# Output-integer stage of a quantized audio tower: a new split and order of the products and maxima

### What does this kernel compute?

```python
def act_qdq(x):                      # 16-bit integers, one scale for the whole tensor
    scale = jnp.maximum(jnp.max(jnp.abs(x)) / qmax, 1e-12)
    return jnp.clip(jnp.round(x / scale), -qmax - 1.0, qmax) * scale
...
x = act_qdq(x)
up = act_qdq(x @ lpbq_dequant(w_up).T)
gate = act_qdq(x @ lpbq_dequant(w_gate).T)
sig = fixed_qdq_u16(jax.nn.sigmoid(gate))
gate = act_qdq(gate * sig)
o = act_qdq(gate * up)
return o @ lpbq_dequant(w_down).T
```

### What does the change do?

GpSimd's products move to tiles 2, 5, 7, 10, 12, 15 (six instead of five) and its `uq` to tiles 3, 5, 10, 15 (four instead of five). Each of GpSimd's operations first waits until VectorE has done a given number of products. VectorE rounds the gate of tile 0 itself and does products and maxima in runs (`O_ORDER`). ScalarE rounds three up tiles before the gate's scale is there and the rest in the order of `ACT_REST`. GpSimd's wide buffers become two pairs in turn, and the 16-bit buffers turn over the tiles that VectorE multiplies.

```diff
...
         wide = wgT[:].rearrange("p a k n -> p (a k n)").bitcast(I32)[:, 0:UW]
         wide2 = wuT[:].rearrange("p a k n -> p (a k n)").bitcast(I32)[:, 0:UW]
-        O_POOL, UQ_POOL = list(range(1, TL - 1, 3)), list(range(2, TL, 3))
+        wides = [(wide, wide2), (sq[0][:], sq[1][:])]
+        O_POOL, UQ_POOL, G2_DVE = [2, 5, 7, 10, 12, 15], [3, 5, 10, 15], [0]
+        POOL_ORDER = [("uq", 3, 0), ("uq", 5, 0), ("o", 2, 2), ("o", 5, 5), ("o", 7, 5), ("uq", 10, 5), ("o", 10, 8),
+                      ("o", 12, 8), ("uq", 15, 8), ("o", 15, 10)]
+        ACT_FIRST = [("uq", 0), ("uq", 1), ("uq", 2)]
+        ACT_REST = [("g2", 1), ("g2", 2), ("g2", 3), ("uq", 4), ("g2", 4), ("uq", 6), ("g2", 6), ("g2", 5), ("uq", 7),
+                    ("g2", 7), ("uq", 8), ("g2", 8), ("uq", 9), ("g2", 9), ("uq", 11), ("g2", 11), ("g2", 10),
+                    ("uq", 12), ("g2", 12), ("uq", 13), ("g2", 13), ("uq", 14), ("g2", 14), ("g2", 15)]
+        O_ORDER = [("o", 0), ("o", 1), ("max", 0), ("max", 1), ("o", 3), ("o", 4), ("o", 6), ("max", 3), ("max", 4),
+                   ("max", 2), ("max", 6), ("max", 5), ("o", 8), ("o", 9), ("o", 11), ("max", 8), ("max", 9),
+                   ("max", 7), ("max", 11), ("max", 10), ("o", 13), ("o", 14), ("max", 13), ("max", 12), ("max", 14),
+                   ("max", 15)]
         def done_of(eng, n, by_pool, other, pool_name):
...
         def uq_done(eng, n):
             done_of(eng, n, UQ_POOL, "uq_r", "puq_r")
+
+        def g2_done(eng, n):
+            if n in G2_DVE:
+                wait(eng, "dint_r", 1)
+            else:
+                wait(eng, "g2_r", [m for what, m in ACT_REST if what == "g2"].index(n) + 1)
         def o_of(n):
             return gat[:, TURN[n]].bitcast(I32) if n in O_POOL else gat[:, TURN[n]]
...
                 return away[t]
             return raw[TURN[t - 5] % RING] if t < 10 else away[0]
+        def turn_of(n):
+
+            return O_POOL.index(n) if n in O_POOL else n - sum(i < n for i in O_POOL)
+
         def uq_slot(n):
-            return wide if n in O_POOL else gq[(n + 1) % 3][:]
+            return wides[turn_of(n) % 2][0] if n in O_POOL else gq[(turn_of(n) + 1) % 3][:]
         def g2_slot(n):
-            return wide2 if n in O_POOL else g2[n % 3]
+            return wides[turn_of(n) % 2][1] if n in O_POOL else g2[turn_of(n) % 3]
+
+        def slot_free(eng, n):
+
+            i = turn_of(n)
+            if n in O_POOL:
+                wait(eng, "po_r", i - 1)
+            else:
+                wait(eng, "o_r", i - 2)
         def uq_free(eng, n):
-            if n in O_POOL:
-                i = O_POOL.index(n)
-                o_done(eng, O_POOL[i - 1] if i else -1)
-            elif n < 3:
-                p_done(eng, TL - 3 + n)
-            else:
-                o_done(eng, n - 3)
+            if n not in O_POOL and turn_of(n) < 3:
+                p_done(eng, TL - 3 + turn_of(n))
+            elif n in O_POOL and turn_of(n) == 1:
+                p_done(eng, TL - 2)
+            slot_free(eng, n)
         def raw_there(eng, n):
             if TURN[n] < SPILLED:
...
                 nc.vector.tensor_reduce(col["ap"], amax[:, 2], X, ALU.max).then_inc(S["ared"], 1)
                 gathered(dve, "ap")
                 step_of(dve, "pap", col["least_p"], "step_p", "inv_p")
+                nc.vector.tensor_scalar(g2_slot(0), gat[:, TURN[0]], col["inv_p"], None, ALU.mult
+                                        ).then_inc(S["dint_r"], 1)
                 times(dve, "size_u", "step_u", col["unit_u"])
                 times(dve, "size_p", "step_p", col["unit_p"])
                 times(dve, "unit_o", "size_u", col["size_p"])
...
                     nc.vector.tensor_reduce(amax[:, 3, n:n + 1], o_of(n), X, ALU.max,
                                             apply_absolute_value=True).then_inc(S["ao_r"], 1)
-                for n in range(TL):
-                    if n not in O_POOL:
+                for what, n in O_ORDER:
+                    if what == "o":
                         uq_done(dve, n)
-                        wait(dve, "g2_r", n + 1)
+                        g2_done(dve, n)
                         nc.vector.tensor_tensor(gat[:, TURN[n]], g2_slot(n), uq_slot(n), ALU.mult
                                                 ).then_inc(S["o_r"], 1)
-                    if n >= 1 and n - 1 not in O_POOL:
-                        largest_o(n - 1)
-                    if n >= 2 and n - 2 in O_POOL:
-                        largest_o(n - 2)
-                largest_o(TL - 1)
+                    else:
+                        largest_o(n)
                 wait(dve, "ao_r", TL)
                 nc.vector.tensor_reduce(col["ao"], amax[:, 3], X, ALU.max).then_inc(S["ared"], 1)
                 gathered(dve, "ao")
...
                         if c == 0 and m in ON_DVE:
                             k = ON_DVE.index(m)
                             nc.vector.tensor_scalar(part(oq[0], m, e), o_part(c, m, e), col["inv_o"], None, ALU.mult
-                                                    ).then_inc(S["doq_r"], 1)
-                            wait(dve, "doq_r", k + 1)
+                                                    ).then_inc(S["dint_r"], 1)
+                            wait(dve, "dint_r", len(G2_DVE) + k + 1)
                             nc.vector.tensor_copy(part(oh[0], m, e), part(oq[0], m, e)).then_inc(S["doh_r"], 1)
                             wait(dve, "doh_r", k + 1)
                         else:
...
                     nc.scalar.activation(uq_slot(n), raw_of(n), ACT.Copy, scale=col["inv_u"]
                                          ).then_inc(S["uq_r"], 1)
-                wait(act, "sc_r", scalars_at["inv_u"])
-                up_integers(0)
-                wait(act, "sc_r", scalars_at["inv_p"])
-                for n in range(TL):
-                    if n > 0 and n not in UQ_POOL:
-                        up_integers(n)
-                    if n in O_POOL:
-                        uq_free(act, n)
-                    else:
-                        o_done(act, n - 3)
+                def gate_integers(n):
+                    slot_free(act, n)
                     nc.scalar.activation(g2_slot(n), p_of(TURN[n]), ACT.Copy, scale=col["inv_p"]
                                          ).then_inc(S["g2_r"], 1)
+
+                wait(act, "sc_r", scalars_at["inv_u"])
+                for what, n in ACT_FIRST:
+                    up_integers(n)
+                wait(act, "sc_r", scalars_at["inv_p"])
+                for what, n in ACT_REST:
+                    if what == "uq":
+                        up_integers(n)
+                    else:
+                        gate_integers(n)
                 wait(act, "sc_r", scalars_at["inv_o"])
                 for c in range(CH):
...
                         wait(pool, "gq_r", t + 1)
                         nc.gpsimd.tensor_tensor(p_of(t), sq[t % 3][:], gq_slot(t), ALU.mult).then_inc(S["pp_r"], 1)
                 wait(pool, "sc_r", scalars_at["inv_u"])
-                for n in range(TL):
-                    if n in UQ_POOL:
+                for what, n, products in POOL_ORDER:
+                    wait(pool, "o_r", products)
+                    if what == "uq":
                         raw_there(pool, n)
                         uq_free(pool, n)
                         nc.gpsimd.tensor_scalar(uq_slot(n), raw_of(n), col["inv_u"], 0.0, ALU.mult, ALU.add
                                                 ).then_inc(S["puq_r"], 1)
-                    if n in O_POOL:
+                    else:
                         uq_done(pool, n)
-                        wait(pool, "g2_r", n + 1)
+                        g2_done(pool, n)
                         nc.gpsimd.tensor_tensor(o_of(n), g2_slot(n), uq_slot(n), ALU.mult).then_inc(S["po_r"], 1)
             @block.sync
```

More of the change, by code:

```diff
@@ L105, in audio_tower @@
             wo_ps h2_r spilled bns2_r mv2_r ve2_r rstd2_r nb2_r nm2_r nm_r xn2_r x2T_ps x2_r ax_r
-            po_r puq_r doq_r doh_r xi_r xqh_r xq_r ag_r ared par pp_r sc_r ap_r ao_r oq_r oh_r ol_r
+            po_r puq_r dint_r doh_r xi_r xqh_r xq_r ag_r ared par pp_r sc_r ap_r ao_r oq_r oh_r ol_r
             g_ps g_r u_ps raw_r au_r gq_r sig_r sq_r p_r g2_r uq_r o_r""".split()
```

### What does the profiler show before the change?

The page is one execution under the profiler, slowest core; times in us unless marked ns, Lnnn a source line. Parts: engine busy times, 40 slices in busy tenths (PEclk is TensorE's granted clock), DMA queues, the critical chain, the costliest instruction groups (busy, mean ns, idle before and its releaser), DMA issues. The chain is left out here.

```text
span 712.2 us, 14833 instructions
## 1 busy us (share of the span) xinstructions
PE 603.5 (85%) x5185; PEld 463.7 (65%) x5185; DVE 581.5 (82%) x964; ACT 443.1 (62%) x652; POOL 182.6 (26%) x229
## 2 busy tenths in 40 slices
PE   3589999999999999999999876999999900058997
PEld 2466888988888888988887652445433300028997
DVE  7527899999999999999999985887679996995442
ACT  1435576566765676565765544445799958948771
POOL 5311232223321332123322010000167723840000
PEclk9779999999999999999999977999999955579999
DMA  6432244414442244413443102000244154401442
GB/s 195 139 52 31 23 69 69 50 37 49 66 67 37 30 66 66 63 28 43 68 61 49 57 30 90 0 1 1 87 175 173 46 217 155 164 0 46 137 141 87
DMA packets 39719, 52.83 MB, mean 74 GB/s; under 512 B 6493, under 2 KB 32285, under 8 KB 39677
## 3 DMA queue, kind: packets, MB, share of 16 engines
q1 hardware_dynamic: 38524, 51.49, 32.3%
q10 hardware_dynamic: 1152, 0.79, 0.4%
HBM read 22.74 MB, written 16.81 MB: 56 GB/s over the span
## 5 line engine op out<-in xcount | busy, mean ns | idle before, releaser
L904 ACT ACTIVATE pt<-sbr 126x504 f32<-126x504 f32 x192 | 111.9, 617 | 35.9 <-PE ps L710 22.6
L816 DVE TENSOR_TENSOR sbr<-ps,biasT 126x504 f32<-126x504 f32 x192 | 119.9, 674 | 14.5 <-PE ps L691 14.4
L828 DVE TENSOR_REDUCE mx<-ps 126x2 f32<-126x504 f32 (+1 forms) x192 | 121.4, 674 | 12.3 <-PE ps L673 12.1
L670 PE MATMUL ps<-biasN,antib 126*126 126x504 bf16 x192 | 74.3, 387 | 2.8 <-DMA k_st<-kl 2.7
L978 POOL TENSOR_TENSOR ve<-mv,epsc 126x2 f32<-126x2 f32 x32 | 6.3, 195 | 263.9 <-DVE mv L849 263.9
L673 PE MATMUL ps<-k_st,q_st 65*126 65x252 f16 (+1 forms) x512 | 73.8, 245 | 0.0
L673 PEld LDWEIGHTS ps<-k_st,q_st 65*126 65x126 f16 x512 | 59.7, 137 | 17.3 <-issue 2.4
L1180 PE MATMUL ps<-x2t,wgT 128*128 128x504 f16 x288 | 64.5, 383 | 4.0 <-DVE x2t L1355 3.3
L1180 PE MATMUL ps<-x2t,wuT 128*128 128x504 f16 x288 | 63.4, 376 | 4.2 <-ACT raws L1582 4.2
L691 PE MATMUL ps<-q_st,k_st 66*126 66x252 f16 (+1 forms) x512 | 64.3, 248 | 1.7 <-DVE sbr L816 1.3
L1535 PE MATMUL ps<-wdT,raws 128*126 128x256 f16 x480 | 63.1, 273 | 1.0 <-DVE raws L1477 1.0
(11 more groups left out here) (208 smaller groups left out, 1445.2 us busy)
## 6 DMA issues: line engine op xcount, KB each, us to landing
up_raw<-raws SPq DMA_DIRECT2D x11, 756.0 KB, 3.2
x2t<-up_raw SPq DMA_DIRECT2D x6, 756.0 KB, 6.5
q_st<-qh SPq DMA_DIRECT2D x32, 128.0 KB, 3.9
k_st<-kh SPq DMA_DIRECT2D x32, 128.0 KB, 5.1
res<-hall SPq DMA_DIRECT2D x16, 252.0 KB
x2t<-res SPq DMA_DIRECT2D x16, 252.0 KB
out<-x2t SPq DMA_DIRECT2D x16, 252.0 KB
raws<-up_raw SPq DMA_DIRECT2D x5, 756.0 KB, 4.4
```

Of the source, the lines that this page charges most:

```text
L670: nc.tensor.matmul(dst, antib[0:TT], biasN[0:TT, heads[0]:heads[-1] + 1, N - w:N], start=True, stop=True)
L816: nc.vector.tensor_tensor(sbr[0:TT, n % 4].rearrange("p (h w) -> p h w", w=w), ps[0:TT, score_bank[name, n], 0:2 * N].rearrange("p (h w) - ...
L828: nc.vector.tensor_reduce(mx[0:TT, half, first:first + 2 * len(heads) - 1:2], ps[0:TT, score_bank[name, n], 0:2 * N].rearrange("p (h w) -> ...
L904: nc.scalar.activation(pt[0:TT, n // 3 % 2, n % 3], sbr[0:TT, n % 4], ACT.Exp).then_inc(S["exp_r"], 1)
```

### How long did it take before?

| what | value |
|---|---|
| time, median of 3 runs | 715.6 us (713.15 to 717.41) |
| the profiled execution | 714.07 us, its span 712.2 us |
| mean granted TensorE clock, share of full speed | 0.931 |
| busy share: TensorE, VectorE, ScalarE, GpSimd | 85%, 82%, 62%, 26% |
| gate's scale is known (the reciprocal starts) | 591.11 us from the span's start |
| last maximum's reduction over tiles starts | 641.93 us |
| first and last matmul work of the down product | 645.24 us, 708.36 us |

### Did it help?

Faster: a run takes 0.84% less time than it did.

| | before | changed |
|---|---|---|
| time, median of 4 runs each | 715.75 us (713.15 to 717.41) | 708.18 us (707.85 to 711.02) |
| ratio, with its 95% interval | | 0.9916 (0.9893 to 0.9939) |
| profiled execution, its span | 714.07 us, 712.2 us | 711.02 us, 709.2 us |
| stage length (below) | 50.82 us | 45.14 us |
| span up to the stage, span behind it | 591.11 us, 70.27 us | 593.86 us, 70.2 us |

The kernel is faster by 0.8%, about 6 us (4.4 to 7.7 us by the interval). The stage length is read from the trace: from the start of the reciprocal that gives the gate's scale to the start of the last reduction over tiles. The stage is 5.68 us shorter, and what lies behind it is as long as before.

The account below looks back on a forecast made before the run. It took VectorE to set the stage's end: -4.36 us wait, -1.64 us product, +0.4 us later start gave -5.6 us, so 715.6 - 5.6 = 710.0 us, 8 times in 10 between 707.0 and 713.0.

Parts of the forecast that it names:

- wait of 4.36 us: Output-integer stage: VectorE's wait for GpSimd's rounded tile goes, as ScalarE rounds the third product's tile and it is ready before; -4.36 us.
- one of its eleven products: Output-integer stage: VectorE does one product fewer, claimed to save 1.64 us.
- VectorE sets the end of the stage: Stage multiplying rounded gate by rounded up projection: VectorE runs without a gap after one wait; TensorE waits for its last maximum.
- The sum, -4.36 - 1.64 + 0.4 = -5.6 us: Same stage: removed wait, one product fewer on VectorE and later first product, all on the path; -5.6 us.
- The start: Stage opening: VectorE's own rounding of the first gate tile, estimated at 1.1 us, starts the first product 0.4 us later.
- The way to a slower time: Down product: shifted warm-up matmuls halve the granted clock for 8 us, costing 8 us, about 718 us; held unlikely.
- GpSimd's sixth product is off the path: Same stage: even at 4.95 us each, GpSimd's products land before their maxima, so the added one costs nothing.
- price of 3.38 us: Same stage: length of one GpSimd product beside VectorE's maxima, against 4.95 us beside its products.

### Why the prediction came out near, and where it failed

The main cause of the measured outcome: VectorE's part of the output-integer stage lost a wait of 4.36 us and one of its eleven products (1.66 us), and the waits for the count of VectorE's products kept GpSimd's products off VectorE's, without which the same split makes the kernel slower (723.09 us). The stage fell from 50.82 to 45.14 us. The ratio of the times, 0.9916 (0.9893 to 0.9939), is about 6 us. The predicted 710.0 us came out near the measured 708.18 although one argument of the prediction did not hold.

- That VectorE sets the end of the stage: right. In the changed kernel it is busy for 44.76 of the 45 us from 594 to 639, and a product given back to it lengthened the stage by 1.66 us (45.14 to 46.80).
- The sum, -4.36 - 1.64 + 0.4 = -5.6 us: the stage gave -5.68 us. Against the median times, 715.75 and 708.18, it looks 2 us too small, but what sets the time ahead of the stage is the same in both kernels and took 589.05 to 594.89 us over seven profiles, so that excess can't be put down to the change.
- The start: VectorE's own rounding of the first gate tile was estimated at 1.1 us and took 1.01 us. From the reciprocal to the first product it was 1.88 us before and 2.08 after, so the term was 0.2 and not 0.4 us. The sum left out another small cost: three products that began while a GpSimd operation was ending made their runs some 0.1 to 0.2 us longer each (5.16 and 5.10 us for three, 3.46 for two, where three maxima take 4.99 and a free pair 3.36). The two errors lie in opposite directions and largely cancel, which is luck.
- The way to a slower time, a lower clock for the down product because the warm-up matmuls before it come at other times: the idle stretch behind the first eight of them came, 3.23 us of it. The granted clock was 1.00 from 636 us on all the same, before the down product began near 642.3, so it did not happen.
- The step that failed: the argument that "GpSimd's sixth product is off the path" because even at 4.95 us each of its products would land before its maximum. In the changed kernel it was off the path, and each of the six products took 3.39 to 3.41 us; but the reason given does not make it so. It counted only how long GpSimd may take, stretched by VectorE, and not what GpSimd does to VectorE. With the waits for the counts taken out, each GpSimd product did land before its maximum, and yet the stage grew to 58.79 us and the kernel took 723.09 us, 1.1% over the kernel before. VectorE's ten products then took 30.7 us instead of 17.1: a product whose turn came at 598.63, when GpSimd's had begun at 598.24, ended 1.59 us after GpSimd's end. So the counts carried the result, not GpSimd's slack, and the prediction drew on them only for where GpSimd's products start. Its price of 3.38 us "beside VectorE's maxima" was also read from a row that hardly shows it: that product ran from 595.93 to 599.31, and the one maximum beside it ended at 596.49.
- The wait of 4.36 us was also not there for the taking. With it alone removed from the kernel before, by rounding the first three up tiles early and all on ScalarE, the stage shrank by 2.42 us and the time by 0.2%, not clear of noise (ratio 0.9981, 0.9961 to 1.0001), since GpSimd's first product then met VectorE's products and held them for 1.42 us, and a new wait took 0.51 us.

The prediction could have asked for this from the profile before. There a GpSimd product that began at 610.72 was stretched from 3.38 to 4.95 us where the second of these two VectorE products ran beside its first 1.7 us, and the maxima behind cost it nothing more:

```profile
609.05 3.37 DVE L1451 TENSOR_TENSOR gat<-sig,gq 128x1512 f32<-128x1512 int16 x2
612.34 4.99 DVE L1444 TENSOR_REDUCE amax<-gat 128x1 f32<-128x1512 f32 x3
```

So the two products exclude each other; but in that stage of that profile VectorE was always the one that came first. The Trainium skill, in "SBUF — State Buffer", section "Who interferes with whom", says that a VectorE instruction with two SBUF inputs contends with a GpSimd instruction that reads SBUF, that a reduction on trn2 never does, and that issue order decides who blocks. The traces agree on the first two: VectorE's ten products took 30.7 us against 17.1, and ten of its maxima 16.9 us with and without the counts. On the third they agree wherever two products met, as either engine was held (4.95 us on GpSimd, 4.91 on VectorE), but one rounding of GpSimd did not keep its place, which the last section shows.

With the counts in place, the order of VectorE's work mattered little. In the alternating order of the kernel before, with this split, the stage took 54.63 us without counts and 45.82 with counts that put each GpSimd product behind a product that two or more maxima follow. The runs of three products and five maxima gave 0.68 us more, in one profile each, and the times do not show a difference.

### What carries over to other kernels?

When work moves from VectorE to GpSimd, ask not only whether GpSimd is ready in time, but which of VectorE's instructions it will run beside: let it wait for a count of VectorE's two-input products and give it the stretches in which VectorE reduces. A held instruction shows as busy time, with no idle time before it and no releaser, so compare the mean duration of one instruction between kernels (1756 against 3121 ns here) before reading "busy" as work. And judge a change in one stage by the stage's own length in the traces where the code around it scatters by more than the gain.

### What did the runs show of the hardware?

- A VectorE product with two inputs in SBUF and a GpSimd product excluded each other, and the one that began first ran on: GpSimd's took 4.95 us instead of 3.40 when it came second, VectorE's 4.91 instead of 1.72.
- Where several met, products took turns. In the kernel without counts three of VectorE's products alternated with two of GpSimd's and took 11.39 us instead of 5.16.
- GpSimd's one-input rounding takes part in it too: it ran 1.52 to 1.55 us beside maxima and 4.57 us when it came up behind VectorE's products, as these lines of the kernel without counts show:

```profile
629.50 4.57 POOL L1698 TENSOR_SCALAR sq<-x2t,sc 128x1512 int32<-128x1512 f32 x1
631.04 1.72 DVE L1480 TENSOR_TENSOR gat<-sig,gq 128x1512 f32<-128x1512 int16 x1
```

Here the earlier start did not decide: the VectorE product of the second line began 1.54 us behind the rounding and ran at its free length, while the rounding was held until about 632.5. Why it was passed over stays open.

- VectorE's maxima over 1512 numbers were not touched by GpSimd: 1709 to 1718 ns on average in all seven kernels, with and without its products beside them.
